# Output projection weights in the plain buffer turn, 8-bit weights staged elsewhere, the first output unit by inner steps

**Profile.** The page is one execution under the profiler, slowest core; times in us unless marked ns, Lnnn a source line. Parts: engine busy times, 40 slices in busy tenths (PEclk is TensorE's granted clock), DMA queues, the critical chain, the costliest instruction groups (busy, mean ns, idle before and its releaser), DMA issues.

```text
span 2088.8 us, 42516 instructions; the slowest of 8 cores (2062.7 to 2088.8 us)
## 1 busy us (share of the span) xinstructions
PE 2000.9 (96%) x16844; PEld 1624.0 (78%) x16844; DVE 1310.5 (63%) x2054; ACT 829.1 (40%) x773; POOL 133.4 (6%) x176
## 2 busy tenths in 40 slices
PE   5899999999989989999999999999999999999994
PEld 3678888888867768888888888888888888888883
DVE  3867666776656597666446666556666556666763
ACT  4222222222213464444444444344444334444442
POOL 1000000000000000000000000220000220000220
PEclk9999999999989989999999999999999999999997
DMA  9434444444346314111341111551111552110435
GB/s 152 66 61 82 81 82 82 81 80 77 68 83 126 73 62 129 41 42 64 129 151 41 41 42 45 214 212 37 42 41 42 197 198 81 42 42 27 167 110 178
DMA packets 38089, 188.56 MB, mean 90 GB/s; under 512 B 5312, under 2 KB 5312, under 8 KB 25600
## 3 DMA queue, kind: packets, MB, share of 16 engines
q0 software_dynamic: 18368, 119.15, 23.8%
q1 hardware_dynamic: 19520, 66.60, 9.7%
HBM read 203.96 MB, written 41.29 MB: 117 GB/s over the span
## 4 chain that ended last, share of the span: by engine, by line
PE 90%; DVE 4%; DMA 3%; issue 1%; POOL 0%; ACT 0%; DVEq 0%; ACTq 0%; POOLq 0%
PE ps L760 86%; PE ps L698 2%; DMA xs<-x_first 2%; DMA raw<-wo 1%; DVE wsum L1158 0%; PE ps L615 0%; DMA raw<-wga 0%; DVE to_a L1635 0%; DVE yln_a L1360 0%; DVE xo_first L1226 0%; DVE tt L1357 0%; DVE tt L1356 0%; DVE xo_first L1222 0%; PE ps L797 0%; PE ps L660 0%
## 5 line engine op out<-in xcount | busy, mean ns | idle before, releaser
L760 PE MATMUL ps<-fo_a,wsum 128*128 128x280 bf16 x4800 | 582.5, 283 | 0.0
L760 PEld LDWEIGHTS ps<-fo_a,wsum 128*128 128x128 bf16 x4800 | 469.7, 98 | 102.3
L1158 DVE TENSOR_TENSOR wsum<-raw 128x1024 bf16<-128x1024 bf16 x685 | 423.1, 683 | 15.9 <-DMA raw<-wo 13.9
L984 ACT ACTIVATE raw<-wu,off 128x4096 bf16<-128x4096 uint8 x96 | 355.4, 3704 | 158.1 <-PE ps L760 158.1
L760 PE MATMUL ps<-xo_first,wsum 128*128 128x280 bf16 x2944 | 362.0, 285 | 11.0 <-DVE og L1451 5.4
L760 PEld LDWEIGHTS ps<-xo_first,wsum 128*128 128x128 bf16 x2944 | 289.8, 99 | 77.1 <-issue 12.3
L760 PE MATMUL ps<-ho_a,wsum 128*128 128x280 bf16 x2560 | 311.0, 283 | 0.0
L760 PEld LDWEIGHTS ps<-ho_a,wsum 128*128 128x128 bf16 x2560 | 249.9, 98 | 55.4 <-issue 1.1
L1102 ACT ACTIVATE t<-ps 128x560 f32<-128x560 f32 x137 | 87.3, 637 | 483.2 <-PE ps L760 471.5
L1494 DVE TENSOR_TENSOR t<-ps,t 128x560 f32<-128x560 f32 x137 | 101.6, 741 | 231.4 <-PE ps L760 230.6
L760 PE MATMUL ps<-fo_a,raw 128*128 128x280 bf16 x1920 | 238.6, 283 | 0.0
(11 more groups left out here) (193 smaller groups left out, 1476.1 us busy)
## 6 DMA issues: line engine op xcount, KB each, us to landing
y_acc<-yb POOLq DMA_DIRECT2D x24, 1120.0 KB, 4.5
yb<-y_acc POOLq DMA_DIRECT2D x24, 1120.0 KB, 6.0
wu<-wg SPq DMA_DIRECT2D x34, 512.0 KB, 3.7
wu<-wu SPq DMA_DIRECT2D x34, 512.0 KB, 3.5
wu<-wdn SPq DMA_DIRECT2D x32, 512.0 KB, 3.6
raw<-wf POOLq DMA_DIRECT2D x8, 1024.0 KB, 8.6
raw<-wzg POOLq DMA_DIRECT2D x8, 1024.0 KB, 8.2
raw<-wz POOLq DMA_DIRECT2D x8, 1024.0 KB, 8.5
```

What stands on the lines that cost most here:

```text
L760: ins = t.matmul(ps[:, 2 * slot + b, 0:w], lhs, op[:, k, b * w:(b + 1) * w], start=(pos in (M5, M2, M1) and k == 0), stop=(k == 7), skip_g ...
L984: a.activation(weights(R, u)[:].rearrange("p a b c -> p (a b c)"), wu8[i % 2][:].rearrange("p a b c -> p (a b c)"), AF.Identity, bias=off[ ...
L1158: v.tensor_tensor(W[:, i], A[:, one], A[:, two], op).then_inc(s_ws, 1)
```

**Timings so far.**

- median of the runs: 2087.85 us
- profiled execution: 2090.6 us
- span of core 2 in it, the slowest: 2088.8 us
- even cores 0, 4, 6: 2085.1, 2083.5, 2081.1 us
- odd cores 1, 3, 5, 7: 2068.9, 2070.3, 2064.6, 2062.7 us
- TensorE busy (core 2): 2000.9 us, 96%
- VectorE busy: 1310.5 us, 63%
- ScalarE busy: 829.1 us, 40%

**Task.**

```python
# x: (4, 2048, 2048), weights of attention 2048 x 2048, of the FFN 8192 x 2048 in 8 bits
xn = _rmsnorm(x, rms_w, EPS)
out_gate = silu(xn @ Wga.T) * (xn @ Wgb.T)
f = sigmoid(xn @ Wf.T + Wf_b)
z = (xn @ Wz.T) * sigmoid(xn @ Wzg.T)
h = linear_scan(f, z)                       # h_t = f_t * h_(t-1) + z_t
y = (out_gate * h) @ Wout.T + Wout_b        # output projection, then + residual
x = layernorm(x + y + x)
# FFN: weights (wq - 128) * scale
x = layernorm(x + (silu(x @ Wg.T) * (x @ Wu.T)) @ Wd.T)
```

**Change tried.** The output units' weights keep the turn `l % 3` instead of being shifted by one, so that each takes a buffer that one unit less has to leave. The first of them is put ahead of the loads of residual tokens on GpSimd's queue. The third raw buffer is now that of the last output unit; the first 8-bit weights are therefore staged in the place of the gate buffer `sg`, and the next two wait for the last output unit. The first output unit runs in the order M5, M2, M1 for inner steps 0 to 6, then step 7 of M5 and M2, M3, M4, step 7 of M1, M6, M7. On the even cores the scan of the first group is run after VectorE's work of the next unit and not before it.

```diff
     def raw_slot_of_load(self, l):
-        if l < self.l_out:
+        if l < self.l_ffn:
             return l % 3
-        if l < self.l_ffn:
-            return (l + 1) % 3
         i = l - self.l_ffn
         if i in (2, 3, 6, 7):
             return 3 + i % 2
-        return 1 - i % 2
+        return i % 2
...
+    wu8_first = at(o_sg, "wu8_first", [128, 4, 8, 128], U8)
...
             def load_u8(i):
                 u = R.u_ffn + i
                 kind, p, _ = R.kinds[u]
-                if i < 2:
+                if i == 0:
+                    sy.wait_ge(s_go, 56)
+                elif i <= 2:
                     last = max(w for w in range(R.u_ffn) if R.raw_slot(w) == 2)
                     sy.wait_ge(s_mm, R.mm[last + 1])
                 else:
                     sy.wait_ge(s_cv, i - 1)
...
+            load_w(l_out)
             load_xr(0)
             load_xr(1)
-            for p in range(8):
+            for p in range(1, 8):
                 load_w(l_out + p)
                 if p >= 3:
                     load_xr(p - 1)
...
+            def out_products(u):
+
+                x, y, z = R.slots(u)
+                T_, H, nb, w = R.dims(u)
+
+                def steps(pos, slot, ks):
+                    for k in ks:
+                        t.wait_ge(s_go, 7 * k + pos + 1)
+                        for b in range(nb):
+                            ins = t.matmul(ps[:, 2 * slot + b, 0:w], wsum[R.so[u] % 2][:, SUM_OF[pos], k, :],
+                                           R.go[:, pos, k, b * w:(b + 1) * w], start=(k == 0), stop=(k == 7))
+                    return ins
+
+                t.wait_ge(s_d, R.two[u])
+                t.wait_ge(s_ws, R.ws[u] + 1)
+                steps(M5, x, range(7))
+                t.wait_ge(s_ws, R.ws[u] + 2)
+                t.wait_ge(s_e, R.two[u] - 1)
+                steps(M2, y, range(7))
+                t.wait_ge(s_ws, R.ws[u] + 3)
+                t.wait_ge(s_e, R.two[u])
+                steps(M1, z, range(7))
+                steps(M5, x, (7,)).then_inc(s_mm, 1)
+                steps(M2, y, (7,)).then_inc(s_mm, 1)
+                t.wait_ge(s_t, R.two[u] + 1)
+                product(u, M3)
+                t.wait_ge(s_t, R.two[u] + 2)
+                product(u, M4)
+                steps(M1, z, (7,)).then_inc(s_mm, 1)
+                t.wait_ge(s_ws, R.ws[u] + 4)
+                t.wait_ge(s_c, R.two[u] + 1)
+                product(u, M6)
+                t.wait_ge(s_ws, R.ws[u] + 5)
+                t.wait_ge(s_c, R.two[u] + 2)
+                product(u, M7)
...
             v.wait_ge(s_pv, 8)
-            scan(N_FIRST_UNITS - 1)
+            if R.second:
+                scan(N_FIRST_UNITS - 1)
             for u in range(N_FIRST_UNITS, R.N):
+                if u == N_FIRST_UNITS + 1 and not R.second:
+                    scan(N_FIRST_UNITS - 1)
```

More of the change, by code:

```diff
@@ L115, in __init__ @@
                 self.loads.append([u, u])
-        self.l_out = self.load_of[self.u_out]
         self.l_ffn = self.load_of[self.u_ffn]
@@ L289, in build_program @@
     s_u8 = [sem(f"s_u8{j}") for j in range(2)]
+    s_u8_first = sem("s_u8_first")
     s_xr = [sem(f"s_xr{j}") for j in range(2)]
@@ L456, in load_u8 @@
                 src = d_dn[p] if kind == "d" else d_gu[kind][p]
-                sy.dma_start(out=wu8[i % 2][:], in_=src).then_inc(s_u8[i % 2], 16)
+                if i == 0:
+                    sy.dma_start(out=wu8_first[:], in_=src).then_inc(s_u8_first, 16)
+                else:
+                    sy.dma_start(out=wu8[i % 2][:], in_=src).then_inc(s_u8[i % 2], 16)
             last_down = R.u_down[3] - R.u_ffn
@@ L858, in tensor_program @@
                     plain_unit(u)
+                    continue
+                if u == R.u_out:
+                    out_products(u)
                     continue
@@ L976, in convert @@
                 u = R.u_ffn + i
-                a.wait_ge(s_u8[i % 2], 16 * (i // 2 + 1))
+                if i == 0:
+                    a.wait_ge(s_u8_first, 16)
+                else:
+                    a.wait_ge(s_u8[i % 2], 16 * ((i + 1) // 2))
                 if i in (2, 3):
@@ L984, in convert @@
                 a.activation(weights(R, u)[:].rearrange("p a b c -> p (a b c)"),
-                             wu8[i % 2][:].rearrange("p a b c -> p (a b c)"),
+                             (wu8[i % 2] if i else wu8_first)[:].rearrange("p a b c -> p (a b c)"),
                              AF.Identity, bias=off[:, 0:1]).then_inc(s_cv, 1)
```

**Forecast.** The even cores set the time, with TensorE busy 96% of the span, so only its gaps count. Waits 12.3 plus clock 7.2 less added stalls 1.2, about 18 us, gave 2070 us, range 2065 to 2077.

**Effect.** Change in run time: -0.77%.

The changed kernel takes 2071.73 us (median), the one before 2087.96 us in the same comparison: a ratio of 0.9923, 95% interval 0.9907 to 0.9938. By core the spans are 2070.9, 2056.5, 2068.9, 2049.3, 2068.9, 2054.3, 2065.6 and 2050.7 us; the even cores still set the time, and the odd ones became 10 to 21 us shorter.

What follows compares the result with a forecast made beforehand.

Steps and rivals of the forecast that it cites:

- Main cause: Last gates unit and first output unit: TensorE's 5.4 and 4.0 us waits for output weights both go, 9.4 us.
- The clock: Behind the three TensorE gaps: stretches at lower granted clock go, some 7 us in all.
- The third term: Behind the first scan's wait: 1.5 us of lost clock regained, counted as an estimate.
- The moved scan: Gates, even cores: scan behind the next unit's work gives back 2.9 us, may delay VectorE work by 0.5 us.
- The new order of steps: First output unit: M3 follows two single steps and must wait for a ScalarE copy, about 0.7 us added.
- The staging: First 8-bit weights: their staging starts early enough either way and is worth nothing.
- The rival that did not come: Output loads meet residual tokens, second weights stay late, new order adds stalls: about 2092 us; slower by over 2%: 0.01.

Runs made afterwards that it cites:

- the weights' part of the change alone: Kernel before with only the buffer turn, the first output load's queue place and the 8-bit staging changed: median 2073.4 us, ratio 0.9927.

**Why the prediction was right, and where it was not.**

The forecast was 2070 us in a range of 2065 to 2077; 2071.7 was measured.

**Main cause, right.** The forecast took the gaps of 5.4 and 4.0 us for waits for the output projection's weights. These used to come into a buffer that was free one unit too late. VectorE, which works in order, stood up to 9.5 us for them ahead of its weight sums, and only behind these did it free the PSUM banks that TensorE needed. With the plain turn and the first load ahead of the residual tokens both gaps are gone. With these and the staging of the 8-bit weights alone the kernel took 2073.4 us, ratio 0.9927, against 0.9923 for the whole change; with the turn undone alone gaps of 3.8 and 3.3 us came back and core 2 lost 11.9 of the 19.1 us that it had gained from the gates to the start of the FFN.

**The clock, right in size, but not general for one of the three.** The forecast added some 7 us for the stretches of lower granted clock behind the gaps. On core 2 they make 7.4 us: behind each of the two later gaps the granted clock was 0.50 for 2 us and 0.66 or 0.61 for 5 us (2.7 and 2.95 us lost), behind the first one 0.83 for 2 us and 0.66 for 4 us (1.7 us lost), and all three are at 1.00 now. The Trainium skill, TensorE: Matmul & The Clock Gate, section Part 1: The HAM clock gate, says that the gate has two levels, 1.2 and 2.4 GHz, and falls to the lower one after idleness; the 0.50 and 1.00 of these stretches agree, though not every wait here was followed by a fall. The third term, 1.5 us behind the wait at the first scan, was true of core 2 and not in general. On core 0 the kernel before had the same wait of 2.9 us, and from 114 to 124 us its clock was 1.00. With the scan moved but the 8-bit weights loaded into the third buffer, that wait was absent, and yet the clock of core 2 was 0.62 from 106 to 110 us, behind a train of nine short waits, none above 1.7 us.

**The sum on core 2.** By these terms the gates should be 12.2 us shorter (5.4 and 2.9 us of waits less 0.5 us of a new one, and 4.4 us of clock); they took 487.1 us instead of 499.2. The output units, from first to last matmul, should be 6.0 us shorter (4.0 us of wait and 2.95 us of clock less 1.0 us for the new order); they took 112.5 us instead of 118.5. The remaining 0.9 us lies in the layernorm, up to the first matmul of the FFN, which took 15.4 us instead of 16.4; among the even cores of the changed kernel alone it varies from 15.3 to 16.3 us.

**The moved scan, right on the trace, small in the time.** It was to give 2.9 us. With it put back the wait returned on core 2 and its gates took 491.1 us instead of 487.1, but the kernel's two lowest times were 2072.8 and 2073.7 us, 1 to 2 us more than the changed kernel's median. Its own price, forecast as 0.5 us of delay for VectorE's work, was a wait of 0.5 us.

**The new order of steps, right as a cost, without a gain.** The forecast was a new wait of 0.7 us, and 0.8 us was measured. With the ordinary order there was no such wait and none for operands, and the output units took 111.5 us on every even core against 112.5 with the new order. So the order costs 1.0 us and brings nothing: the early weights alone had closed the gaps. On core 2 the whole way from the gates to the FFN hides this cost (634.5 against 634.6 us), because the layernorm was 0.8 us longer in the execution with the ordinary order. The lowest times, 2070.1 with the ordinary order and 2070.7 us with the new one, don't resolve it.

**The staging, wrong.** The forecast said that the first 8-bit weights start early enough either way, so that their new home is worth nothing. In the plain turn the third buffer belongs to the last output unit. With the weights loaded there, ScalarE stood 9.5 us for them, TensorE waited 9.8 us instead of 2.7 for the squares behind them, and the kernel took 2080.7 us instead of 2071.7. The sum held all the same, because the changed kernel has the staging: it brings nothing over the kernel before, and without it 9 us of the 16 are lost. The step missed that moving one tenant of a buffer moves the time at which the next one may start.

**The rival that did not come.** The way to a slower kernel was that loads and residual tokens meet on the way in. They do meet, but in the order of the change the weights are ahead: the output loads took 8.2 us at the median from issue to landing. With the tokens first one was 14.5 us from issue to the first sum, and the DMA engines were busy the whole time from 585 to 590 us. That agrees with the Trainium skill, DMA: Bandwidth & Descriptors, section Issuing engines are not separate DMA queues, by which DMAs run on the same 16 engines whichever engine started them. That they interleave there, as the section also says, these rows don't show.

**How near the number was, and why.** The forecast of 18 us was worked out for core 2, which gained 19.1 us; the time moved 16 us. Core 2 was the slowest core of the execution that the rows were read from, with the longest waits and the most lost clock, and that execution (2090.6 us) lay 2.6 us above the kernel's median. The other even cores gained 17.2, 11.9 and 13.6 us in the same stages. So it is in part luck that forecast and time agree within 2 us: on core 4 the same three waits make 9.7 us and not 12.3, and a sum from its rows would have been smaller. In the changed kernel's profile core 0 is the slowest, with 46.3 us from its last squares to its end (core 2 42.7) and 12.3 us for each of its last 16 stores to land (8.3 on core 2). Why its stores were slow in that execution stays open.

**What to carry to other kernels.**

When an in-order engine waits for a load, follow it to what it would have done next: here a wait for weights in VectorE's stream showed as TensorE's wait for a freed bank. With few buffers in turn, move the first load of a stage to the buffer that is left earliest and ahead of loads that aren't urgent, and then look who takes over the buffer last in the stage, since the next stage's first load inherits that wait. A gap of TensorE can cost half to three quarters as much again in clock (2.7 us behind 5.4, 2.95 behind 4.0) or nothing, so that is to be read per gap and core from the stretch behind it. The slowest core of one execution shows the largest losses; the other cores tell what a change is worth in general.

**What the runs showed that was not expected.**

The same wait is not followed by the same clock. With the weights' part of the change alone, core 2 had the 2.9 us wait of the first scan and ran on at full clock; with only the scan put back it had the same wait and ran at 0.65. The stretches behind the wait, first of the weights' part alone, then of the scan put back (columns as in the stretches above):

```profile
110.00:112.00 2.00, 0.22 (x2) 0.00 (x0) 1.97 (x4) 0.00 (x0) 0.53 (x1) 1.00 0.07 8
112.00:114.00 2.00, 0.89 (x8) 0.77 (x9) 1.82 (x3) 0.24 (x1) 0.00 (x0) 1.00 0.97 135
114.00:118.00 4.00, 4.00 (x36) 3.27 (x35) 3.40 (x7) 2.36 (x4) 0.00 (x0) 1.00 0.92 188
```

```profile
112.00:114.00 2.00, 1.64 (x12) 1.26 (x13) 1.90 (x4) 0.96 (x2) 0.00 (x0) 0.84 0.88 168
114.00:118.00 4.00, 4.00 (x24) 2.81 (x23) 2.60 (x5) 1.00 (x2) 0.00 (x0) 0.65 0.72 150
```

In the 4 us from 114 to 118 us the one issued 36 matmuls and the other 24. With the turn of the buffers undone, core 2's wait of 3.8 us was followed by 4 us at 0.50, and its wait of 3.3 us by 4 us at 1.00. So the clock lost behind a wait of 3 to 4 us was between nothing and some 3 us here, from core to core and run to run. What decides between the two is not shown.
